# Routed experts: the hidden bias as a matrix product into PSUM, relu and both fp16 parts read from PSUM

## The edit

The experts' biases are loaded from memory as 4 rows for each half (partitions 0 to 3, and again 32 to 35), scaled and split into an fp16 high and low part (`b1r`). A pattern `spread` has 1 in row j (and 32 + j) for columns of block j and 0 elsewhere. For each half tile one product of `b1r` with `spread` opens the accumulation in all 512 columns of the bank; the 24 products of weights follow. ScalarE then writes relu to fp16 straight from PSUM, without the factor 1/32, and VectorE forms max(PSUM, 0) less that high part. The factor 1/32 goes into the token's share. `choose_bias`, `e_hb` and `e_h` are gone.

```diff
-            nc.vector.tensor_scalar(norm[:, :, D + 1:ROW], wts[:], tanh_g[0:S, 3:4], 1.0 / WS, ALU.mult, ALU.mult
+            nc.vector.tensor_scalar(norm[:, :, D + 1:ROW], wts[:], tanh_g[0:S, 3:4], 1.0 / (WS * WS), ALU.mult, ALU.mult
...
-                    if first:
-                        choose_bias(j)
...
         def _(sp):
+            for r in (0, 32):
+                sp.dma_start(b32[r:r + 4, :].rearrange("j (e c p) -> j e c p", e=E, c=2),
+                             A["eb1"].rearrange("e (c j p) -> j e c p", c=2, j=4)).then_inc(rows_in, 16)
...
             def expert(i):
-                first[i] = pe.snap(pe.value_load(tile_expert[0:1, i:i + 1], min_val=0, max_val=E - 1) * WN)
+                e = pe.value_load(tile_expert[0:1, i:i + 1], min_val=0, max_val=E - 1)
+                first[i], at_b[i] = pe.snap(e * WN), pe.snap(e * 256)
...
                 if j % 4 == 0:
-                    wait(pe, biased, 2 * (i - 2) + j // 4 + 1)
+                    wait(pe, h_lo, 2 * (i - 2) + j // 4 + 1)
+                    nc.tensor.matmul(p1[:, 2 * (i % 2) + j // 4, :], b1r[:, bass.ds(at_b[i] + j // 4 * 128, 128)],
+                                     spread[:], start=True, stop=False)
...
             transpose(0)
+            pe.wait_ge(b_lo, 1)
+            pe.wait_ge(spread_made, 2)
...
-                    if j == HC1 // 2 and i + 1 < MAXT:
+                    if j == HC1 // 2 - 1 and i + 1 < MAXT:
                         transpose(i + 1)
...
+            act.wait_ge(rows_in, 32)
+            act.wait_ge(b_set, 1)
+            nc.scalar.activation(b1r[0:4], b32[0:4], ACT.Copy, scale=WS).then_inc(b_hi, 1)
+            nc.scalar.activation(b32h[32:36], b32[32:36], ACT.Copy, scale=WS).then_inc(b_hi, 1)
             split_x(0)
...
-                    nc.scalar.activation(h32[:, c, :], hb[:, c, :], ACT.Relu, scale=1.0 / WS).then_inc(relu_done, 1)
-                    act.wait_ge(relu_done, n + 1)
+                    act.wait_ge(up_done, 2 * i + c + 1)
                     wait(act, down_done, i - HR + 1)
-                    nc.scalar.activation(hh[:, i % HR, c * 512:(c + 1) * 512], h32[:, c, :], ACT.Copy
+                    nc.scalar.activation(hh[:, i % HR, c * 512:(c + 1) * 512], p1[:, 2 * (i % 2) + c, :], ACT.Relu
...
-                nc.vector.tensor_tensor(hl[:, i % HR, c * 512:(c + 1) * 512], h32[:, c, :],
-                                        hh[:, i % HR, c * 512:(c + 1) * 512], ALU.subtract).then_inc(h_lo, 1)
+                nc.vector.scalar_tensor_tensor(out=hl[:, i % HR, c * 512:(c + 1) * 512], in0=p1[:, 2 * (i % 2) + c, :],
+                                               scalar=0.0, in1=hh[:, i % HR, c * 512:(c + 1) * 512], op0=ALU.max,
+                                               op1=ALU.subtract).then_inc(h_lo, 1)
...
+            nc.vector.memset(b1r[:], 0.0).then_inc(b_set, 1)
+            dve.wait_ge(b_hi, 2)
+            nc.vector.scalar_tensor_tensor(out=b1r[32:36], in0=b32[32:36], scalar=WS, in1=b32h[32:36], op0=ALU.mult,
+                                           op1=ALU.subtract).then_inc(b_lo, 1)
...
-            for i in range(MAXT + LAG):
-                if i < MAXT:
-                    for c in range(2):
-                        n = i * 2 + c
-                        dve.wait_ge(up_done, n + 1)
-                        wait(dve, relu_done, n - 1)
-                        nc.vector.tensor_tensor(
-                            hb[:, c, :].rearrange("p (j s) -> p j s", j=4),
-                            p1[:, 2 * (i % 2) + c, :].rearrange("p (j s) -> p j s", j=4),
-                            tile_b1[:, i, 4 * c:4 * c + 4].unsqueeze(2).to_broadcast([128, 4, 128]), ALU.add
-                        ).then_inc(biased, 1)
-                        if c == 0 and i + 1 < MAXT:
-                            split_x(i + 1)
-                if i >= LAG:
-                    result(i - LAG)
+            for i in range(MAXT + LAG + 1):
+                if i > LAG:
+                    result(i - LAG - 1)
+                if 1 <= i <= MAXT:
+                    low(i - 1, 1)
+                if i + 1 < MAXT:
+                    split_x(i + 1)
                 if i < MAXT:
                     low(i, 0)
-                    if i + 1 < MAXT:
-                        read_row(i + 1)
-                    low(i, 1)
+                if i + 1 < MAXT:
+                    read_row(i + 1)
...
+            nc.gpsimd.memset(spread[:], 0.0).then_inc(spread_set, 1)
+            pool.wait_ge(spread_set, 1)
+            for r in (0, 32):
+                nc.gpsimd.affine_select(out=spread[r:r + 4].rearrange("p (j s) -> p j s", j=4),
+                                        in_=spread[r:r + 4].rearrange("p (j s) -> p j s", j=4),
+                                        compare_op=ALU.not_equal, fill=1.0, base=0, pattern=[[-1, 4], [0, 128]],
+                                        channel_multiplier=1).then_inc(spread_made, 1)
```

More of the change, by code:

```diff
@@ L1495, in _, with shared_expert_phase @@
                                     wT[0:E, 0].rearrange("p (g t) s -> p g (t s)", g=4), ALU.subtract)
-def shared_expert_phase(nc, A, x_res, xh, xl, norm, wh, wl, wT, b2, slot_idx, tile_hot, tile_b1, xg, stage, arrived,
-                        tanh_g):
+def shared_expert_phase(nc, A, x_res, xh, xl, norm, wh, wl, wT, b2, slot_idx, tile_hot, xg, stage, arrived, tanh_g):
     LAG, RING = 3, 4
@@ L1512, in shared_expert_phase @@
         b1 = sb("s_b1", [128, E + 1, HC1])
-        bsel = sb("s_bsel", [128, MAXT, E])
         gate = sb("s_gate", [S, 1])
@@ L1518, in shared_expert_phase @@
         p2 = ps("s_p2", [128, TG, 512])
-        names = ("b1_in", "w_hi", "w_lo", "up_done", "relu_done", "h_hi", "h_lo", "down_done", "bias_chain",
+        names = ("b1_in", "w_hi", "w_lo", "up_done", "relu_done", "h_hi", "h_lo", "down_done",
                  "added", "gate_made", "scattered")
-        (b1_in, w_hi, w_lo, up_done, relu_done, h_hi, h_lo, down_done, bias_chain, added, gate_made,
+        (b1_in, w_hi, w_lo, up_done, relu_done, h_hi, h_lo, down_done, added, gate_made,
          scattered) = (sem(f"s_{n}") for n in names)
@@ L1592, in _ @@
             dve.wait_ge(gate_made, 1)
[L1594 to L1601, removed]
             def add(g):
@@ L1672, in _, with routed_experts_phase @@
                 second(NG - 1, j)
-def routed_experts_phase(nc, x_res, wh, wl, tile_expert, tile_hot, tile_b1, xg, acc, out, ident32):
+def routed_experts_phase(nc, x_res, wh, wl, A, tile_expert, tile_hot, xg, acc, out, ident32):
     XR, HR, YR = 3, 3, 3
@@ L1686, in routed_experts_phase @@
         xth, xtl = sb("e_xth", [128, 2, D], F16), sb("e_xtl", [128, 2, D], F16)
-        hb, h32 = sb("e_hb", [128, 2, 512]), sb("e_h32", [128, 2, 512])
         hh, hl = sb("e_hh", [128, HR, FF1], F16), sb("e_hl", [128, HR, FF1], F16)
         y = sb("e_y", [128, YR, D])
+        b32, b32h = sb("e_b32", [36, FF1 * E // 4]), sb("e_b32h", [36, FF1 * E // 4], F16)
+        b1r = sb("e_b1r", [36, FF1 * E // 4], F16)
+        spread = sb("e_spread", [36, 512], F16)
         lane = sb("e_lane", [128, 1])
@@ L1695, in routed_experts_phase @@
         p2 = ps("e_p2", [128, 2, 512])
[L1696 to L1699, removed]
+        names = ("x_transposed", "x_hi", "x_lo", "up_done", "h_hi", "h_lo", "down_done",
+                 "y_ready", "y_out", "based", "laned", "row_parts", "row_read", "stored", "rows_in", "b_set", "b_hi", "b_lo", "spread_set", "spread_made")
+        (x_transposed, x_hi, x_lo, up_done, h_hi, h_lo, down_done, y_ready, y_out, based, laned,
+         row_parts, row_read, stored, rows_in, b_set, b_hi, b_lo, spread_set,
+         spread_made) = (sem(f"e_{n}") for n in names)
         xt_in = [sem(f"e_xt_in{i}") for i in range(XR)]
@@ L1717, in _ @@
             wfh, wfl = (w[:].rearrange("p e n -> p (e n)") for w in (wh, wl))
-            first = {}
+            first, at_b = {}, {}
             def expert(i):
-                first[i] = pe.snap(pe.value_load(tile_expert[0:1, i:i + 1], min_val=0, max_val=E - 1) * WN)
+                e = pe.value_load(tile_expert[0:1, i:i + 1], min_val=0, max_val=E - 1)
+                first[i], at_b[i] = pe.snap(e * WN), pe.snap(e * 256)
             def transpose(i):
@@ L1734, in up @@
                 if j % 4 == 0:
-                    wait(pe, biased, 2 * (i - 2) + j // 4 + 1)
+                    wait(pe, h_lo, 2 * (i - 2) + j // 4 + 1)
+                    nc.tensor.matmul(p1[:, 2 * (i % 2) + j // 4, :], b1r[:, bass.ds(at_b[i] + j // 4 * 128, 128)],
+                                     spread[:], start=True, stop=False)
                 at = [first[i] + (k * FF1 + j * 128) for k in range(KD)]
[L1737 to L1740, removed]
+                to = p1[:, 2 * (i % 2) + j // 4, (j % 4) * 128:(j % 4 + 1) * 128]
+                for k in range(KD):
+                    kk = slice(k * 128, (k + 1) * 128)
+                    h, l = wfh[:, bass.ds(at[k], 128)], wfl[:, bass.ds(at[k], 128)]
```

(52 more changed lines are left out.)

## What the kernel has to compute

```python
h = jnp.maximum(jnp.einsum('td,edh->teh', flat, ew1) + eb1[None, :, :], 0.0)
eo = jnp.einsum('teh,eho->teo', h, ew2) + eb2[None, :, :]
routed = jnp.einsum('teo,te->to', eo, comb)      # comb: 0 but for two experts of a token
return shared + routed.reshape(b, s, -1)
```

## Baseline

| | |
|---|---|
| time, median of 3 (lowest to highest) | 1872.6 us (1863.29 to 1874.73) |
| the profiled execution's own time | 1867.17 us |
| its span | 1865.3 us |
| TensorE (PE), VectorE (DVE), ScalarE (ACT) busy | 78%, 69%, 59% of the span |
| routed phase: first load issued, last `down` ends | 1596.54, about 1849 us |
| 1600 to 1700 us: PE, DVE, ACT busy; granted clock | 90.93, 54.14, 39.17 us; 0.98 |
| 1700 to 1800 us: the same | 92.41, 53.55, 40.06 us; 1.00 |
| 1460 to 1500 us (router's end, shared expert's start) | 20.02, 17.70, 13.98 us of 40; 0.67 |

### One profiled run, no edit

The page is one execution under the profiler, slowest core; times in us unless marked ns, Lnnn a source line. Parts: engine busy times, 40 slices in busy tenths (PEclk is TensorE's granted clock), DMA queues, the critical chain, the costliest instruction groups (busy, mean ns, idle before and its releaser), DMA issues. The chain is left out here.

```text
span 1865.3 us, 42267 instructions
## 1 busy us (share of the span) xinstructions
PE 1455.9 (78%) x15716; PEld 1040.0 (56%) x15716; DVE 1290.9 (69%) x3282; ACT 1106.7 (59%) x2236; POOL 231.4 (12%) x193
## 2 busy tenths in 40 slices
PE   1899999999999819405478988898863479699996
PEld 1566766676667615205346566566643257577775
DVE  6577777767776784586568898888877565555553
ACT  5466666666666615665268888888861366334332
POOL 5300010001000021300320000000000510022222
PEclk9999999999999969757679999999985679899998
DMA  4100001001000010000100000000004744322223
GB/s 140 51 18 18 18 20 33 18 18 32 21 18 10 2 51 1 0 0 1 49 21 14 25 26 14 25 25 26 5 4 90 192 152 137 92 42 37 42 36 64
DMA packets 52062, 74.14 MB, mean 40 GB/s; under 512 B 4905, under 2 KB 41090, under 8 KB 51842
## 3 DMA queue, kind: packets, MB, share of 16 engines
q1 hardware_dynamic: 45298, 63.15, 11.9%
q0 software_dynamic: 6576, 8.39, 2.7%
HBM read 50.27 MB, written 23.08 MB: 39 GB/s over the span
## 5 line engine op out<-in xcount | busy, mean ns | idle before, releaser
L518 ACT ACTIVATE a_pt<-a_ps_t 125x336 f16<-125x336 f32 x256 | 102.6, 448 | 107.6 <-PE a_ps_t L449 107.3
L1171 ACT ACTIVATE a_p<-a_s,a_nb 112x375 f32<-112x375 f32 x256 | 140.9, 598 | 29.4 <-DVE a_nb L1272 29.4
L290 PE MATMUL a_ps_o<-a_vh,a_pt 125*128 125x64 f16 (+1 forms) x1536 | 152.8, 183 | 3.4 <-ACT a_pt L1184 0.8
L292 PE MATMUL a_ps_o<-a_vh,a_pt 125*128 125x64 f16 (+1 forms) x1536 | 151.1, 182 | 0.0
L291 PE MATMUL a_ps_o<-a_vl,a_pt 125*128 125x64 f16 (+1 forms) x1536 | 151.0, 182 | 0.0
L1096 PE MATMUL a_ps_t<-ident,a_p 112*128 112x112 f32 x768 | 117.7, 282 | 42.0 <-ACT a_p L1171 40.9
L510 ACT ACTIVATE a_p<-a_ps_s,a_nb 112x375 f32<-112x375 f32 x256 | 143.8, 573 | 3.1 <-DVE a_scaled L590 3.1
L290 PEld LDWEIGHTS a_ps_o<-a_vh,a_pt 125*128 125x128 f16 x1536 | 133.2, 97 | 17.3 <-ACT a_pt L1184 8.7
L291 PEld LDWEIGHTS a_ps_o<-a_vl,a_pt 125*128 125x128 f16 x1536 | 130.7, 98 | 10.9 <-issue 0.2
L1272 DVE CUSTOM_DVE_ANT_0 a_s<-a_s,a_fill 112x375 f32<-112x375 f32 x256 | 129.9, 546 | 5.5
L1096 PEld LDWEIGHTS a_ps_t<-ident,a_p 112*128 112x128 f32 x768 | 79.0, 145 | 97.2 <-issue 81.6
(11 more groups left out here) (333 smaller groups left out, 4751.1 us busy)
## 6 DMA issues: line engine op xcount, KB each, us to landing
w_stage<-in_w SPq DMA_DIRECT2D x72, 256.0 KB
a_ctx<-in_ctxT SPq DMA_DIRECT2D x16, 375.0 KB, 3.7
ctx<-a_cx SPq DMA_DIRECT2D x16, 375.0 KB, 4.5
a_cx<-ctx SPq DMA_DIRECT2D x16, 375.0 KB, 3.2
slots_in<-r_zeros SPq DMA_DIRECT2D x1, 4637.5 KB, 26.0
e_xt<-slots_in SPq DMA_DIRECT2D x35, 132.5 KB, 2.1
a_mask<-in_mask SPq DMA_DIRECT2D x16, 164.1 KB, 2.4
x_res<-in_x SPq DMA_DIRECT2D x1, 1792.0 KB, 9.6
```

Of the source, the lines that this page charges most:

```text
L290: nc.tensor.matmul(out, wh, mh, start=(i == 0), stop=False)
L292: last = nc.tensor.matmul(out, wl, mh, start=False, stop=(i == n - 1))
L518: nc.scalar.activation(pt[:, g % 2, i, 0, :, 0:S], ps_t[0:KV, i, 0:NKV * S].rearrange("p (t s) -> p t s", t=NKV), ACT.Copy).then_inc(pt_hi, 1)
L1171: nc.scalar.activation(p32[:, g % 2, i, 0:NC], s2[:, g % 2, i, :], ACT.Exp, bias=nb[:, g % 2, i:i + 1], scale=-1.0).then_inc(exp_done, 1)
```

## A guess before measuring

TensorE was taken to set the routed stage's time. Products 11 us plus late start 5.5 us less 3 us won in the shared expert gave 13.5 us slower: 1886 us, between 1872 and 1898.

## On the chip

The edit cost 0.72% of the run time.

| | before | after |
|---|---|---|
| median of 19 runs (lowest to highest) | 1869.15 us (1861.4 to 1879.42) | 1882.59 us (1876.37 to 1890.81) |
| ratio to before, 95% interval | | 1.0072 (1.0054 to 1.0090) |
| span of the profiled execution | 1865.3 us | 1876.9 us |
| routed stage: first load issued | 1596.54 | 1593.55 |
| first product of weights or bias rows | 1600.49 | 1604.51 |

The kernel became slower by 0.72%, which is 13.5 us, with 10 to 17 us in the interval. The step is the distance between two results 30 tiles apart, divided by 30. Before, it is read from these two rows, and the first product from the third.

A forecast was written before the change was run, and what follows sets the result against it.

The forecast's parts named there:

- TensorE is the bound of the stage: Routed experts, 1596.5 to about 1849 us: TensorE busy in 9 tenths of nearly every slice, VectorE and ScalarE half idle.
- The trace's wait on the bias sum: Tile's first product, 31 times: 16.2 us taken for TensorE's own register load, which stays, so none of it is won.
- The products: Routed stage, TensorE: 70 products of 512 columns at about 0.22 us, 15 us, some 4 hidden by gaps, 11 us added.
- The late start: Start of the routed stage: preparing bias rows and splitting x makes it ready at 1605.7 instead of 1600.3, 5.5 us.
- The passes: Preparation of bias rows: two ScalarE passes over 2048 columns at 2.0 us each and one VectorE pass at 2.3 us.
- the rows' transfer: Start of the routed stage: 2.5 us for the bias rows to land.
- The shared expert's phase: Shared expert's first group: eight choices of bias, 8.9 us, leave VectorE; slow-clocked TensorE hides most, 3 us won.

## Review

### Why the prediction was right in its size, and where it missed

The main cause of the 13.5 us: TensorE sets the time of the routed stage, and the change adds work to it and delays its start, while nearly all that it removes is on engines that wait for TensorE. With the 70 products of bias rows left out, the kernel took 9.0 us less (ratio to before 1.0024 for 1.0072), and the routed stage, from its first load to its last result, 9.85 us less. With the loading and splitting of the bias rows left out, it took 5.6 us less (1.0042), and the stage 6.83 us less. With both left out, only the relief of VectorE and ScalarE remained, and the time was not to be told from that of before (0.9993, 0.9977 to 1.0009). By the intervals the 9.0 us are good to some 4 us and the 5.6 to some 5; the stage's distances, each from one trace, agree with them.

- **TensorE is the bound of the stage, and neither of the other two engines sets the end.** Right for the steady tiles. Between two results 30 tiles apart VectorE's busy time fell from 114.75 to 75.97 us and ScalarE's from 83.79 to 47.32 us, and without the products the time from one tile to the next stayed at 7.07 us. Passed over were the first tiles: there TensorE waited 1.00 and 1.07 us for the low part of x before. With the relief alone these two waits are gone, and the stage is 1.5 us shorter.
- **The trace's wait on the bias sum is not one.** The trace of the kernel before put 16.2 us of TensorE's idle time down to VectorE's bias sum; the prediction read in the code that this sum was done two tiles earlier, and put the time down to TensorE's own register load of the expert's number. Right. After the change the idle time is 16.1 us with no bias sum in the kernel. When in the kernel before only the load, with the multiplication that makes an address of it, was moved to a tile's third block, the idle time left the tile's start and stood there (0.42 us in one tile, 0.40 on average). Had the wait been real, the change would have won those 16 us, more than its products cost.
- **The products: 15 us less 4 hidden behind gaps, 11 us.** Right in kind, a little too large: 9.0 us by the times, 9.3 us by the step from tile to tile, 7.333 for 7.068 us. One product keeps the next off for 0.31 to 0.32 us and not 0.22, but two of them in a tile bring back 0.37 us of gaps (0.63 less the step's growth of 0.265) where some 0.12 were reckoned. Both sizes were off, in opposite directions. The Trainium skill, "TensorE: Matmul & The Clock Gate", section "Back-to-back issue gap", gives about 131 ns for a matmul of 512 columns and about 81 ns for one of 128 as the spacing in a long stream of weight loads and matmuls. This case's traces agree with neither: the next product starts 0.31 to 0.32 us after one of 512 columns, and products of 128 columns start 0.05 to 0.06 us apart; the measured values hold. That 70 times 131 ns, an estimate of 9.2 us, comes near the 9.0 us is no confirmation, since the 9.0 us are the spacing less the gaps that came back.
- **The late start: 5.5 us.** Right in kind, too small by the traces: the first product came 10.96 us after the stage's first load instead of 3.95, 7.0 us later; left out, the preparation gave back 6.8 us of the stage and 5.6 us of the time. The passes were sized well (1.91, 1.91 and 2.28 us for 2.0, 2.0 and 2.3). The term that was mis-sized is the rows' transfer: it was taken as 2.5 us, and ScalarE could begin 4.0 us after the stage's first load.
- **The shared expert's phase: 3 us won.** This step has no support. The prediction took 8.9 us of choices of bias off VectorE, in the phase ahead of the routed stage, and counted 3 as gained. Taken out of the kernel before alone, they moved nothing that can be measured (0.9999, 0.9983 to 1.0014). The profile after does show the routed stage beginning 3.0 us earlier, at 1593.55 for 1596.54 us, which looks like this gain. But another execution with the code of before up to there begins it at 1604.79 us, and three with the code of after at 1596.76, 1598.42 and 1599.26. Whether up to 3 us were won stays open; 8.9 are shut out.

That the forecast of 13.5 us in total met the 13.5 us measured to the tenth is luck: the interval runs from 10 to 17 us, and the misses cancel. The products were 2 us too dear, the start 1.5 us too cheap by the traces, and 3 us of gain was counted where all the relief together gave 1.3 us by the times (itself not told from nothing) and 1.5 us in the routed stage, in another place than forecast. The 1886 us that were forecast stood on 1872.6 us for the kernel before, the median of three; with 19 executions that is 1869.15 us, which is why the measured time is 1882.59 us at the same difference.

### What to carry to other kernels

Moving work from VectorE and ScalarE to TensorE gained only where TensorE waited for them, here some 1.5 us in the stage's first tiles, and a named releaser is no proof of such a wait: ask in the code which count the semaphore must reach and when that was reached, and look for a register load in the same place. In this stream with its short gaps an added product cost 0.13 us net and not its own 0.31, and the one-time preparation, on which the stage's first product depends, cost the stage 6.8 of the 7.0 us by which it delays that product. Load and split such constants in an earlier phase whose engines have slack (this was not tried here), and take no difference of phase starts between two single traces for an effect before the scatter of identical code is known.

### What was not expected of the hardware

- A register load of TensorE, with the multiplication behind it, left idle time at both places where it was tried: 0.52 us on average at tile starts (16.2 us, listed 31 times) and 0.40 us at the third block (11.7 us, 29 times).
- The load of the bias rows, two transfers of 32 KB, was issued at 1593.55 and ScalarE used it at 1597.55 us, 4.0 us later. The first tile's load of x, issued behind it at 1594.26, was used at 1597.90 us, 3.6 us later, where in the kernel before, with nothing ahead of it, that took 2.2 us. Why both took longer stays open.
- One ScalarE pass over 4 partitions of 2048 columns took 1.91 us, against 0.60 us for 128 partitions of 512: here the columns set the time, not the amount of data.
- In all seven traces the shared expert's first group stands nearly still for some 20 to 30 us around 1480 to 1508 us, while GpSimd issues the scatter; TensorE is at its lower clock level for all or most of it (granted 0.50 to 0.59 from 1480 to 1500 us; 0.50, 1.2 GHz, before). It ends 5.3 to 6.8 us after the start of GpSimd's last scatter instruction: at 1505.33 us before, 1506.07 after, and 1512.19 in a kernel with the same code as before up to there. The start of the routed stage scatters by several us as well. The cause stays open.
